# Negated row maxima sent by DMA and found a quarter of a head earlier, and a rebuilt end of a transformer kernel

### What does this kernel compute?

```python
def _L1_attn_ref(x, Wq, bq, Wk, bk, Wv, bv, Wo, bo):
    q = (x @ Wq + bq).reshape(B, S, H, DK)
    k = x @ Wk + bk
    v = x @ Wv + bv
    scores = jnp.einsum('bshd,btd->bhst', q, k) / np.sqrt(DK).astype(x.dtype)
    w = jax.nn.softmax(scores, axis=-1)
    out = jnp.einsum('bhst,btd->bshd', w, v).reshape(B, S, H * DV)
    return out @ Wo + bo
...
def _L1_ffn_ref(hidden_states, W1, b1, W2, b2):
    h = jax.nn.relu(jnp.einsum('bsh,hi->bsi', hidden_states, W1) + b1)
    return jnp.einsum('bsi,ih->bsh', h, W2) + b2
...
    x = x + _L1_attn_ref(_layernorm(x, axis=-1), ...)
    x = x + _L1_ffn_ref(_layernorm(x, axis=-1), ...)
```

### Which lines change?

- The pair matmuls take the queries with a stride of four tokens, so that partition p of `m16` holds the maxima of queries 4p to 4p+3. `turn_max` and ScalarE's `place_max` go; the DMA queue of SyncE writes `m16` to HBM and reads it back as one row into `qlm`.
- The pair matmuls and reductions are shifted: four pairs (before: two) of the head after the next are made in a head, and the maxima of the next head are complete after five of its eight slots rather than seven.
- The layer norm of token blocks 0 to 2 ahead of the feed-forward block moves from head 63 and behind it into heads 56 to 60: statistics in heads 56 to 58, normalisation tile by tile in heads 57 to 59, transposes in heads 58 to 60.
- For head 63 GpSimd adds six of the eight steps and does not fold; TensorE sums the columns of both halves of the sum and of the last two steps itself (24 small matmuls). The last group's reciprocals are spread over the partitions by matmuls (`spread_reciprocals`), not by DMA. The down projection takes each quarter as soon as it is ready.

```diff
...
+                if follow(turn, c):
+                    place_max(turn, c + 1)
...
+            def place_max(turn, c):
+
+
+                sp.wait_ge(rowmax_ready, turn * HEADS + c + 1)
+                sp.dma_start(maxima.rearrange("o (p t) -> (o p) t", t=TPB), m16[:, :]).then_inc(max_out, 16)
+                sp.wait_ge(max_out, turn * (16 * HEADS) + 16 * (c + 1))
+                sp.dma_start(qlm[DK:DK + 1, c % RING, :], maxima).then_inc(max_in[c % 2], 16)
+
             double_query(0, 0)
             double_query(0, 1)
+            place_max(0, 0)
             attention(sp, head)
-            share_reciprocals(ALL // GROUP - 1)
             for b in range(NB):
...
             def head(turn, c):
+                sum_probabilities(turn, c, (1, 2))
+                if closing(turn) and 1 <= c % GROUP < NB:
+                    rsqrt_rows(4, c % GROUP - 1)
                 if follow(turn, c):
-                    sum_probabilities(turn, c, range(1, ADDS + 1))
+                    sum_probabilities(turn, c, range(3, ADDS + 1))
+                    fold(turn, c)
                 else:
-                    sum_probabilities(turn, c, (1, 2))
-                    for b in range(NB - 1):
-                        rsqrt_rows(4, b)
-                    sum_probabilities(turn, c, range(3, ADDS + 1))
-                fold(turn, c)
+                    sum_probabilities(turn, c, range(3, SUMMED + 1))
 
             attention(pool, head)
             for b in range(NB - 1):
...
@@ -588,12 +605,6 @@
                 nc.scalar.activation(qhh[0:DK, c % RING, :], ps[head_rows(c), SM, :], ACT.Identity,
                                      bias=bq[:, c % HEADS:c % HEADS + 1]).then_inc(qh_ready, 1)
 
-            def place_max(turn, c):
-
-                act.wait_ge(tr_ready, turn * HEADS + c + 1)
-                nc.scalar.activation(qlm[DK:DK + 1, c % RING, :], small16[DK:DK + 1, 0:BT],
-                                     ACT.Copy).then_inc(t2_ready, 1)
-
             def exp_step(turn, c, j):
                 act.wait_ge(st_ready, turn * (HEADS * STEPS) + c * STEPS + j + 1)
                 if c > 0:
...
 
+            def normalise_tile(b, t):
+
+
+                if t == 0:
+                    dve.wait_ge(rstd_ready, 3 * NB + b + 1)
+                i = TPB * b + t
+                last = V.tensor_scalar(xn[:, i, :], x[:, i, :], moments[:, i, 0:1], rstd[:, i:i + 1],
+                                       ALU.subtract, ALU.mult)
+                if t == TPB - 1:
+                    last.then_inc(xn_ready, 1)
+
             def head(turn, c):
                 after = follow(turn, c)
                 i = c % GROUP
...
                 earlier_group = turn * 2 + c // GROUP - 1
                 parity = (c // GROUP - 1) % 2
-                if after == 0:
-
-                    dve.wait_ge(wo_added, ALL // GROUP - 2)
-                    for b in range(NB - 1):
-                        row_stats(4, b)
                 if after:
-                    pair_max(turn, c + 1, 2)
+                    pair_max(turn, c + 1, 4)
                 if c % 2 == 0 and after > 1:
                     low_query(turn, c + 2)
                     low_query(turn, c + 3)
                 if after:
-                    pair_max(turn, c + 1, 3)
+                    pair_max(turn, c + 1, 5)
                 if c > 0:
                     add_output(turn, c - 1)
+                if prepares:
+                    normalise_tile(i - 1, 0)
                 if after:
-                    pair_max(turn, c + 1, 4)
-                    pair_max(turn, c + 1, 5)
+                    pair_max(turn, c + 1, 6)
+                    pair_max(turn, c + 1, 7)
+                    row_max(turn, c + 1)
                 if c > 0:
                     add_denominators(turn, c - 1)
-                if after:
-                    pair_max(turn, c + 1, 6)
+                if prepares:
+                    normalise_tile(i - 1, 1)
+                if after > 1:
+                    pair_max(turn, c + 2, 0)
+                if prepares:
+                    normalise_tile(i - 1, 2)
                 if c >= GROUP and 2 <= i < 2 + PAIRS:
                     normalise_pair(earlier_group, parity, i - 2)
                 if c >= GROUP and i == GROUP - 1:
                     add_group(earlier_group, parity, turn + (c // GROUP - 1) // 2)
-                if after:
-                    pair_max(turn, c + 1, 7)
-                    row_max(turn, c + 1)
+                if after > 1:
+                    pair_max(turn, c + 2, 1)
                 if c >= GROUP and i == 0:
                     invert(earlier_group)
+                if closing(turn) and i < NB - 1:
+                    dve.wait_ge(wo_added, ALL // GROUP - 2 + FREE["wo_added"])
+                    row_stats(4, i)
                 if after > 1:
-                    pair_max(turn, c + 2, 0)
-                    pair_max(turn, c + 2, 1)
-                if after == 0:
-                    for b in range(NB - 1):
-                        normalise(4, b)
+                    pair_max(turn, c + 2, 2)
+                    pair_max(turn, c + 2, 3)
+                if prepares:
+                    normalise_tile(i - 1, 3)
 
             for n in range(MPAIRS):
                 pair_max(0, 0, *FIRST[n], n)
...
+                dve.wait_ge(o_added, last_group * GROUP + 2 * k + 2)
+                V.tensor_tensor(osum[:, 1, k, :], bank((SM, OB)[k % 2]), osum[:, 1, k, :], ALU.mult).then_inc(normed, 1)
             add_ffn(0)
             add_group(last_group, 1, NB - 1)
-            dve.wait_ge(wo_added, last_group + 1)
+            dve.wait_ge(wo_added, last_group + 1 + FREE["wo_added"])
             row_stats(4, NB - 1)
+            normalise(4, NB - 1)
             add_ffn(1)
-            normalise(4, NB - 1)
             add_ffn(2)
             add_ffn(3)
 
...
-                        pe.wait_ge(t2_ready, turn * HEADS + c + 1)
+                        pe.wait_ge(max_in[c % 2], turn * (8 * HEADS) + 16 * (c // 2 + 1))
                     last = mm(dst, kh1[:, keys[a]], qlm[:, slot, :], start=False, stop=True)
                 last.then_inc(st_ready, 1)
 
@@ -1238,20 +1270,12 @@
                 if at is None:
                     at = MX
                     pe.wait_ge(mx_free, turn * (HEADS * MPAIRS) + c * MPAIRS + i)
-                rows = slice((i // 2) * P, (i // 2 + 1) * P)
                 for a in range(2):
                     half = slice(DK * a, DK * (a + 1))
                     m = 2 * (i % 2) + a
-                    last = mm(bank(at + a), qhh[half, c % RING, rows], khh[half, m * BT:(m + 1) * BT], start=True,
+                    last = mm(bank(at + a), qhh[half, c % RING, :].rearrange("d (p t) -> d t p", t=TPB)[:, i // 2, :], khh[half, m * BT:(m + 1) * BT], start=True,
                               stop=True)
                 last.then_inc(mx_ready, 1)
-
-            def turn_max(turn, c):
-
-                pe.wait_ge(rowmax_ready, turn * HEADS + c + 1)
...
@@ -1266,13 +1290,17 @@
                               stop=(t >= KT - 2))
                 last.then_inc(pv_done, 1)
 
+            def sum_columns(c, parts):
+                for k, part in enumerate(parts):
+                    for r in range(P // QW):
+                        last = mm(ps[r * QW:(r + 1) * QW, SM, 0:P], onehot[:, c % GROUP, :],
+                                  part[:, r * P:(r + 1) * P], start=(k == 0), stop=(k == len(parts) - 1))
+                last.then_inc(den_psum, 1)
+
             def denominators(turn, c):
 
                 pe.wait_ge(folded, turn * HEADS + c + 1)
-                for r in range(P // QW):
-                    last = mm(ps[r * QW:(r + 1) * QW, SM, 0:P], onehot[:, c % GROUP, :],
-                              acc[:, c % 2, 0, r * P:(r + 1) * P], start=True, stop=True)
-                last.then_inc(den_psum, 1)
+                sum_columns(c, [acc[:, c % 2, 0, :]])
 
...
@@ -1303,58 +1331,63 @@
 
                 scores(turn, c, 0)
                 scores(turn, c, 1)
+                if closing(turn) and 3 <= i <= NB + 1:
+                    pe.wait_ge(xnT_ready, 3 * NB + i - 2)
                 if makes:
+                    if c > 1:
+                        pe.wait_ge(den_added, turn * HEADS + c - 1)
+                    if c >= GROUP and c % GROUP == 0:
+                        pe.wait_ge(wo_added, turn * 2 + c // GROUP - 1 + FREE["wo_added"])
                     make_queries(c + 2, turn + (c + 2) // HEADS)
                 if after:
-                    max_pair(turn, c + 1, 2)
+                    max_pair(turn, c + 1, 4)
                 if c > 0:
                     weigh_values(turn, c - 1, QUADS - 1)
                 if after:
-                    max_pair(turn, c + 1, 3)
+                    max_pair(turn, c + 1, 5)
 
                 scores(turn, c, 2)
                 scores(turn, c, 3)
                 if after:
-                    max_pair(turn, c + 1, 4)
```

(149 more changed lines are left out.)

1 line of the change is left out of this document (removed).

### What did one profiled run look like?

How to read it: one execution, slowest core, us unless ns; L and a number is a source line. 1 busy time by engine, 2 the same in 40 slices (tenths; PEclk the granted TensorE clock), 3 DMA queues, 4 the chain that set the end, 5 groups by cost and what they waited for, 6 DMA issues and landing times.

```text
span 1770.1 us, 28602 instructions
## 1 busy us (share of the span) xinstructions
PE 1663.2 (94%) x10104; PEld 740.8 (42%) x10104; DVE 1115.0 (63%) x1612; ACT 729.6 (41%) x951; POOL 1338.9 (76%) x698
## 2 busy tenths in 40 slices
PE   4899988998899999999999999999999999999987
PEld 2798875665233333333333333333333333333335
DVE  6993555556566667566655666666567566666661
ACT  4000113334355545454445445444455454454432
POOL 5885223111599999899988998998899899899990
PEclk8999997999699999999999999999999999999999
DMA  2111100000000010010001000100100010010001
GB/s 77 36 24 28 39 21 27 19 27 3 4 4 4 7 28 4 4 28 4 4 5 29 7 4 4 28 4 4 30 4 6 4 28 4 4 28 4 4 1 48
DMA packets 37501, 28.22 MB, mean 16 GB/s; under 512 B 17392, under 2 KB 31984, under 8 KB 37360
## 3 DMA queue, kind: packets, MB, share of 16 engines
q1 hardware_dynamic: 36928, 26.17, 5.9%
q10 hardware_dynamic: 432, 0.21, 0.1%
HBM read 17.85 MB, written 4.33 MB: 13 GB/s over the span
## 4 chain that ended last, share of the span: by engine, by line
PE 74%; DVE 15%; issue 7%; POOL 2%; ACT 1%; DMA 0%; DVEq 0%; SPq 0%; POOLq 0%; ACTq 0%
PE ps L1265 21%; PE ps L1227 11%; PE ps L1231 10%; PE ps L1245 8%; DVE cmax L894 5%; PE ps L1165 3%; PE ps L1119 2%; PE ps L1063 2%; DVE qlm L907 2%; DVE osum L935 2%; PE ps L1281 2%; PE ps L1295 2%; PE ps L1172 1%; PE ps L1273 1%; PE ps L1174 1%
## 5 line engine op out<-in xcount | busy, mean ns | idle before, releaser
L481 POOL TENSOR_TENSOR acc<-acc,pr 128x1024 f32<-128x1024 f32 x384 | 911.4, 2373 | 105.9 <-ACT pr L603 77.5
L894 DVE TENSOR_REDUCE cmax<-ps 128x1 f32<-128x1024 f32 x512 | 626.0, 1223 | 450.8 <-PE ps L1245 448.8
L603 ACT ACTIVATE pr<-ps 128x1024 f32<-128x1024 f32 x512 | 496.8, 1021 | 569.2 <-PE ps L1231 569.2
L1265 PE MATMUL ps<-pr,vt 128*64 128x512 f32 x2048 | 497.0, 605 | 12.5 <-DVE osum L915 12.5
L1227 PE MATMUL ps<-qhh,khl 128*128 128x512 f16 x1024 | 394.2, 385 | 5.7 <-issue 5.2
L1231 PE MATMUL ps<-qlm,kh 65*128 65x512 f16 x1024 | 392.4, 383 | 0.0
L1265 PEld LDWEIGHTS ps<-pr,vt 128*64 128x64 f32 x2048 | 129.7, 136 | 213.0 <-issue 176.4
L1245 PE MATMUL ps<-khh,qhh 64*128 64x512 f16 x1024 | 201.5, 390 | 18.0 <-DVE cmax L894 17.3
L1245 PEld LDWEIGHTS ps<-khh,qhh 64*128 64x128 f16 x1024 | 49.6, 93 | 309.8 <-DVE cmax L894 174.9
L1227 PEld LDWEIGHTS ps<-qhh,khl 128*128 128x128 f16 x1024 | 100.4, 98 | 159.7 <-issue 66.8
L481 POOL TENSOR_TENSOR acc<-pr 128x1024 f32<-128x1024 f32 x64 | 150.2, 2346 | 8.0 <-ACT pr L603 8.0
(11 more groups left out here) (166 smaller groups left out, 1720.3 us busy)
## 6 DMA issues: line engine op xcount, KB each, us to landing
share<-inverses SPq DMA_DIRECT2D x16, 512.0 KB, 6.4
qhh<-qhh SPq DMA_DIRECT2D x64, 64.0 KB, 1.9
scratch<-ukk SPq DMA_DIRECT2D x32, 96.0 KB, 1.9
sub<-scratch SPq DMA_DIRECT2D x64, 48.0 KB, 1.9
ew<-in_ew SPq DMA_DIRECT2D x24, 128.0 KB, 2.2
x<-in_x SPq DMA_DIRECT2D x4, 256.0 KB, 5.4
out<-x SPq DMA_DIRECT2D x4, 256.0 KB, 2.3
wq<-in_wq SPq DMA_DIRECT2D x1, 512.0 KB, 5.0
```

The lines of the kernel that those rows point to most:

```text
L481: nc.gpsimd.tensor_tensor(acc[:, c % 2, :, :], first, pr[:, j, :, :], ALU.add).then_inc(pool_acc, 1)
L603: nc.scalar.activation(pr[:, j, :, :], ps[:, 2 * (j % 2):2 * (j % 2) + 2, :], ACT.Exp).then_inc(p_ready, 1)
L894: V.tensor_reduce(cmax[:, c % 2, i // 2, i % 2:i % 2 + 1], ps[:, at:at + 2, :].rearrange("p b c -> p (b c)"), AX.X, ALU.max).then_inc(mx_f ...
L1265: last = mm(ps[DK * a:DK * (a + 1), OB, :], vt[:, t, :], pr[:, t // 2, a, :], start=(t < 2), stop=(t >= KT - 2))
```

### What were the times without the change?

| what | value |
|---|---|
| median of 3 runs | 1769.21 us (1767.87 to 1769.24) |
| the profiled execution: time, span | 1772.03 us, 1770.1 us |
| busy share of the span: TensorE, GpSimd, VectorE, ScalarE | 94%, 76%, 63%, 41% |
| TensorE idle in the whole span ahead of the pair matmuls (line 1245), ahead of weighing the values (line 1265) | 18.0 us, 12.5 us |
| 20 us of attention (1020 to 1040 us): TensorE, GpSimd, VectorE, ScalarE busy | 19.68, 19.30, 14.03, 9.76 us |
| the small DMA of a query (64 KB), issue to landing | 1.9 us |
| the DMA of the shared reciprocals (512 KB), issue to landing | 6.4 us |

### What did the forecast say?

The prediction took TensorE to set attention's pace, GpSimd close behind, and a chain from GpSimd's last sum to the projection to bound the end behind head 63. 1769 - 20 - 10 + 3 + 2 = 1744 us, range 1734 to 1757 us.

### Did it help?

About level: a run takes 0.39% more time than it did.

| | median us | runs | profiled span us |
|---|---|---|---|
| before | 1770.60 (1767.87 to 1772.65) | 6 | 1770.1 |
| after | 1776.74 (1776.05 to 1779.99) | 6 | 1775.0 |

After takes 1.0039 times as long as before, with a 95% interval of 1.0026 to 1.0053: 6 us slower, where 25 us faster was forecast (1769 to 1744 us).

What follows compares the result with a forecast made beforehand.

Steps and rivals of the forecast that it cites:

- the term for the statistics and tiles of the layer norm that move into the heads: Heads 56 to 60: statistics and twelve tiles on VectorE may hold the pair matmuls back, costing 2 us.
- the transposes that move in: Behind head 63: about 1.7 us of transposes are not saved but only move into heads 58 to 60.
- Transposes of the maxima: Each head: taking out four transposes on TensorE saves 0.31 us, so 64 heads give back 20 us.
- the way to the slow side: Pair matmuls: strided weight loads take twice 93 ns, 95 us over 512 pairs, ending near 1840 us; slower had chance 0.06.
- The row of maxima by two DMAs: Each head: two DMAs take about twice 1.9 us, with over 8 us of TensorE's work before their use; no wait.
- The rebuilt end: Behind head 63: 14 us replace 22.7 us, leaving 7 us gained; down projections without waits give 3 us more, 10 us in all.
- the four spreads of reciprocals: Behind head 63: four spreads at about 0.6 us each, within the new stretch of 14 us.
- the six column sums: Behind head 63: six column sums of at most 0.65 us, 3.9 us together, within the new stretch of 14 us.
- the wait of the first down projection: Behind head 63: each of four down projections loses a 0.78 us wait for the last quarter, saving 3 us.
- The start: Ahead of head 0: two more pair reductions at about 1.5 us each cost 3 us.
- the starting point: Whole kernel: the time before the change, taken as 1769 us, from which the sum begins.

### Why was the prediction wrong?

**Main cause.** The kernel became 6 us slower because, in three heads near the end (57 to 59 of 0 to 63), VectorE waited for reciprocal roots that GpSimd had been given behind two additions of the same head; these waits made most of the 26.4 us by which heads 56 to 62 became longer, and this was more than the 21.5 us that the other heads and the end gave back. Moving that one instruction of GpSimd ahead of the additions in each of the three heads took the kernel from 1776.74 to 1754.14 us. With the twelve normalising instructions of VectorE left out and the waits kept it still took 1770.95 us in one execution. The waits are three, 10.0 us in sum. Behind each, the first tile took 2.36 us, where one alone takes 0.34 us, as GpSimd had just begun its next addition; the reduction of a pair of score matmuls, which TensorE needs, came after that, and TensorE idled for 4.2 to 4.7 us, 13.6 us in sum. Behind the first two of these the granted clock was 0.50 for at least 4 us. So 10 us of waiting on an engine that is busy for 63% of the span became 22 us of the kernel.

**The step that failed** was the term for the statistics and tiles of the layer norm that move into the heads, put at 2 us. It gave a price for work on VectorE and did not ask when the tile's input is made. The diff had the answer: the root stood behind `sum_probabilities(turn, c, (1, 2))` on GpSimd, the tile ahead of `pair_max(turn, c + 1, 6)` on VectorE, and the trace of the kernel before showed GpSimd busy for 19.30 us of a 20 us stretch, so it could not run ahead. Heads 56 to 62 took 26.4 us longer than before. Against the kernel with all of the change but this move they took 28.4 us longer (162.3 us against 133.9 us); less 1.7 us for the transposes that move in, the term measured 26.7 us. A smaller part of it is a statistics instruction that takes 0.17 us alone and took 1.79 to 2.00 us while GpSimd added: TensorE idled for 2.21, 1.62 and 1.62 us behind the three.

**Transposes of the maxima, 20 us expected: half of it.** Heads 1 to 55 gave back 9.1 us, 0.17 us each rather than 0.31 us. The transposes were priced about rightly: between the kernel before with the strided load alone and the changed kernel, heads 1 to 55 fall by 15.3 us (1085.2 to 1069.9 us), 0.28 us each. But the strided load of the queries, which lets the row be written out in order, costs 17 ns for each of eight pairs, 0.14 us per head. With that load alone in the kernel before, the time rose by 8.3 us (1770.53 to 1778.81 us). The forecast named it as the way to the slow side, with a doubled load and 95 us; the mechanism was right, and its size was 17 ns rather than 93 ns, and once per pair rather than twice. It belonged into the sum as well. The Trainium skill (SBUF — State Buffer, "Door 1: The DMA port swizzle", the note on SBUF cachelines) puts the stride that costs nothing at up to 8 bf16 elements, and the queries' fp16 has two bytes as well; by that rule the load would have stayed at 93 ns, and for this weight load, with a stride of 4, the measured 110 ns decides.

**The row of maxima by two DMAs, no wait expected: right.** The matmul that reads the row never idled (0.0 us over 1024 matmuls), although the write took 2.9 us where 1.9 us was assumed. The room was a little smaller than the 8 us expected: from the issue of the write to the first matmul that reads the row at least 7.4 us pass (heads 1 to 63).

**The rebuilt end: right in sum, partly by luck.** Forecast were 10 us and 1.7 us of moved transposes; from the start of head 63 to the end the kernel took 12.4 us less (71.7 to 59.3 us). The stretch up to the last projection came at 12.6 us rather than 14 us: the four spreads of reciprocals took about 1 us each rather than 0.6 us, the six column sums about 1.5 us together rather than 3.9 us. The sum counted the wait of the first down projection twice, as it lies inside the 22.7 us that this stretch replaces, and it took all four waits as 0.78 us, where they were 2.7 us in sum.

**The start: mis-sized.** Two more pair reductions ahead of head 0 were to cost 3 us. Head 0 began 3.8 us later and was 3.7 us shorter, so nothing was lost; why it became shorter was not tested.

With the normalisation put back behind the heads the kernel took 1753.36 us, 17.5 us less than the kernel before (1770.84 us beside it). With the roots early and all else as changed it took 1754.14 us, 10 us above the forecast: 8.3 us is the strided load, and 1.6 us is the starting point (1769 in the sum, 1770.60 us as the median of six runs). That this comes out so well is partly luck. The statistics and tiles still cost 6.3 us rather than 2 us there (heads 56 to 62: 141.9 us against 133.9 us with the normalisation behind the heads, less 1.7 us for transposes), and the start cost nothing rather than 3 us.

### What carries over to other kernels?

When work moves into a loop that runs at its pace already, price not only its busy time but the moment at which its input is made: look up where the producer stands in the order of its engine, and put it ahead of that engine's long, waiting instructions. Work with a free engine can still stop the bottleneck if the engine works in order and holds something that the bottleneck needs next. A change in the layout of a stationary operand (the weights of a matmul) can have a price per exposed load, here 17 ns for each of 512 pairs; multiply such a price by the number of loads before calling it small.

### What did the runs show of the hardware?

- A weight load of 64 x 128 two-byte elements took 92 to 93 ns in one piece and 109 to 110 ns with a stride of four elements, in two kernels; the next matmul began 17 ns later behind each pair of them (319 to 336 ns).
- A 128 x 128 float32 tile from SBUF to SBUF took 0.33 to 0.34 us on VectorE alone and 2.36 us, three times of three, when GpSimd had just begun an addition of 2.34 us; it ended 0.09 us behind it. With the roots early, tiles that began in the middle of an addition took 0.70 to 2.30 us and also ended 0.08 to 0.09 us behind it.
- A gap of 4.7 us on TensorE was followed by a granted clock of 0.50 (1.2 GHz) over the whole piece from 1588 to 1592 us, and by 0.82 in the next 4 us; a gap of 4.22 us was followed by 0.50 from 1616 to 1624 us.
